# Attention steps placed at one per seven products in a fused attention and MLP kernel

## The diff under test

The distance between two attention steps is set by one number, RATE, in products. Before, it is (9216 + 5632) x 0.88 / 1280 = 10.21 and the steps reach into the down products; after, it is 9216 x 0.98 / 1280 = 7.06 and the last step stands within the gate and up products. All queues that sort by `spos` (TensorE, VectorE, ScalarE and the queue of SyncE) follow.

```diff
@@ -85,7 +85,7 @@
     first = [s == 0 or steps[s - 1][0] != steps[s][0] for s in range(NS)]
     last = [s == NS - 1 or steps[s + 1][0] != steps[s][0] for s in range(NS)]
     end_of = [s for s in range(NS) if last[s]]
-    RATE = (GU + NB * DOWN) * 0.88 / NS
+    RATE = GU * 0.98 / NS
     NSLOT = NS + 2
     spos = [int((s + 1) * RATE) for s in range(NSLOT + 2)]
     masks_to = []
```

## What the kernel has to compute

```python
# x: [2, 8192, 2048]; 16 query heads, 4 key/value heads, head size 128
xn = layernorm(x)
q, k = rope(xn @ Wq), rope(xn @ Wk);  v = xn @ Wv
attn = softmax(causal(q @ k.T * 128**-0.5)) @ v          # per head
shared = (silu(xn @ sh_gate.T) * (xn @ sh_up.T)) @ sh_down.T       # 8192 wide
routed = (silu(xn @ r_gate.T) * (xn @ r_up.T)) @ r_down.T * comb_w  # 1024 wide
out = x + attn @ Wo + shared + routed
```

## Baseline

| What | Value |
|---|---|
| Runs | 5018.85, 5019.87, 5153.98 us |
| Profiled execution: time; span | 5017.89 us; 5016.3 us |
| TensorE busy | 4928.6 us (98%) |
| VectorE busy | 2804.1 us (56%) |
| ScalarE busy | 1729.8 us (34%) |
| Granted TensorE clock | 0.997 to 0.998 of full speed |
| Chain that ended last | TensorE 94%, VectorE 3%, DMA 2% |
| Exponential L1033, mean; tanh L1040 | 986 ns; 596 ns |
| Sum L866, mean; mask L852 | 1054 ns; 291 ns |
| Gate and up evacuation L895, L905 | 685 ns; 686 ns |
| Fold L873, cast L877, difference L879 | 692 ns; 427 ns; 692 ns |
| Reciprocal L885 | 3353 ns |

### Profiler output for the unedited kernel

How to read it: one execution, slowest core, us unless ns; L and a number is a source line. 1 busy time by engine, 2 the same in 40 slices (tenths; PEclk the granted TensorE clock), 3 DMA queues, 4 the chain that set the end, 5 groups by cost and what they waited for, 6 DMA issues and landing times.

```text
span 5016.3 us, 75203 instructions; the slowest of 8 cores (5005.2 to 5016.3 us)
## 1 busy us (share of the span) xinstructions
PE 4928.6 (98%) x24456; PEld 2312.5 (46%) x24456; DVE 2804.1 (56%) x3801; ACT 1729.8 (34%) x1899; POOL 76.8 (2%) x148
## 2 busy tenths in 40 slices
PE   7999999999999999999999999999999999999999
PEld 3555444444444444444444444444444444444444
DVE  6776576676666666665666556666444445444000
ACT  5665001333333333333443343433333333333000
POOL 0000000000000000000000000000000000000000
PEclk9999999999999999999999999999999999999999
DMA  8665543565554555545553333334655755755664
GB/s 249 208 203 168 161 96 76 117 140 118 114 136 112 134 119 124 126 111 122 121 119 97 95 88 96 86 95 148 191 180 177 250 178 184 249 176 168 214 183 146
DMA packets 288088, 736.80 MB, mean 147 GB/s; under 512 B 60768, under 2 KB 122464, under 8 KB 244448
## 3 DMA queue, kind: packets, MB, share of 16 engines
q1 hardware_dynamic: 266976, 597.76, 38.3%
q0 software_dynamic: 20736, 134.23, 15.4%
HBM read 769.62 MB, written 142.61 MB: 182 GB/s over the span
## 4 chain that ended last, share of the span: by engine, by line
PE 94%; DVE 3%; DMA 2%; issue 1%; ACT 1%; DVEq 0%; SPq 0%; ACTq 0%
PE bank L707 24%; PE bank L686 19%; PE bank L676 19%; PE bank L641 9%; PE bank L626 9%; PE bank L535 4%; PE bank L547 4%; PE bank L597 2%; PE bank L518 1%; DMA q_d<-qst 1%; DVE rinv L885 1%; DMA xbuf<-xb 0%; DMA kv_d<-kvt 0%; DVE t L759 0%; DVE t L758 0%
## 5 line engine op out<-in xcount | busy, mean ns | idle before, releaser
L1033 ACT ACTIVATE esb<-bank,c_shift 128x1024 bf16<-128x1024 f32 (+3 forms) x1280 | 1262.2, 986 | 2282.9 <-PE bank L626 1751.4
L866 DVE TENSOR_TENSOR acc<-acc,esb 128x1024 f32<-128x1024 f32 (+3 forms) x1216 | 1281.8, 1054 | 654.9 <-ACT esb L1033 587.7
L707 PE MATMUL bank<-slot,ring 128*128 128x512 bf16 x5632 | 1277.7, 379 | 0.0
L686 PE MATMUL bank<-xn,ring 128*128 128x512 bf16 x4608 | 1114.2, 380 | 0.0
L676 PE MATMUL bank<-xn,ring 128*128 128x512 bf16 x4608 | 1111.5, 379 | 0.0
L707 PEld LDWEIGHTS bank<-slot,ring 128*128 128x128 bf16 x5632 | 550.1, 98 | 651.2
L641 PE MATMUL bank<-esb,kvr 128*128 128x512 bf16 (+3 forms) x2560 | 679.6, 347 | 24.9 <-DVE esb L852 24.9
L686 PEld LDWEIGHTS bank<-xn,ring 128*128 128x128 bf16 x4608 | 450.0, 98 | 519.4 <-issue 5.2
L676 PEld LDWEIGHTS bank<-xn,ring 128*128 128x128 bf16 x4608 | 448.9, 98 | 513.6 <-issue 0.7
L626 PE MATMUL bank<-qt,kvr 128*128 128x512 bf16 (+3 forms) x2560 | 679.6, 347 | 1.9 <-DVE qst L762 1.8
L626 PEld LDWEIGHTS bank<-qt,kvr 128*128 128x128 bf16 x2560 | 250.5, 98 | 304.7 <-issue 3.3
(11 more groups left out here) (65 smaller groups left out, 1626.8 us busy)
## 6 DMA issues: line engine op xcount, KB each, us to landing
kvr<-kv_d SPq DMA_DIRECT2D x640, 256.0 KB, 3.7
ring<-wdo_b SPq DMA_DIRECT2D x122, 1024.0 KB, 5.9
ring<-wgu POOLq DMA_DIRECT2D x72, 1024.0 KB, 10.9
xbuf<-xb SPq DMA_DIRECT2D x64, 1024.0 KB, 7.7
ring<-wdo_b SPq DMA_DIRECT2D x61, 768.0 KB, 5.1
slot<-act_d SPq DMA_DIRECT2D x44, 1024.0 KB, 13.7
act_d<-ao SPq DMA_DIRECT2D x288, 128.0 KB, 3.0
wdo_b<-wdo POOLq DMA_DIRECT2D x32, 1024.0 KB, 16.5
```

Source lines behind the costliest of these rows:

```text
L686: mm = e.matmul(psU, ring[w % NRING][:, D + c * 128:D + (c + 1) * 128], xn[blk][:, c * 512:(c + 1) * 512], start=(c == 0), stop=(c == NCH ...
L707: mm = e.matmul(psG[j % 2], ring[w % NRING][:, (i - lo_c) * 128:(i - lo_c + 1) * 128], slots[g % NSLOTS][:, (i % 8) * 512:(i % 8) * 512 + ...
L866: e.tensor_tensor(pair(acc, a), pair(acc, a), pair(esb[s % 3], a), ADD).then_inc(s_sum, 1)
L1033: e.activation(pair(esb[s % 3], a), view(psS, c0, [(512, 2), (1, 512 - c0)]), AF.Exp, bias=c_shift[:, :], scale=SCALE).then_inc(s_exp, 1)
```

## Forecast, written ahead of the run

It took TensorE to bound the stage where the change acts. From 5020 us it added 35 for block 0 and 19 for blocks 1 to 3, making 5074; it predicted 5070 us, range 5030 to 5105.

## On the chip

Slower: a run takes 1.3% more time than it did.

| | Before | After |
|---|---|---|
| Runs shown | 5018.46, 5018.85, 5019.87 us | 5074.13, 5074.40, 5075.85, 5110.35 us |
| Ratio, 95% interval | 1 | 1.0129 [1.0075, 1.0183] |

The account below looks back on a forecast made before the run.

Parts of the forecast that it names:

- two terms for attention, 35 and 19 us: Added TensorE waits: 35 us more than before in block 0, and 19 us in blocks 1 to 3.
- Two waits per unit in block 0: Block 0, 16 units: 2.7 us behind the reciprocal plus 1 us at the fold, about 60 us, 35 more than before.
- the slack carried into it: Block 0, reciprocal wait: slack carried in falls by 0.67 us, as much as the step that hides the queue shortens.
- The prediction's cross-check: Block 0: VectorE's load per unit, near 18.6 us with gaps, exceeds TensorE's 16.9, said to agree with the waits.
- The reciprocal as the heart of it: Block 0: the mask wait comes from the 3.35 us reciprocal; with work behind it, 5.9 us stand ahead of the mask.
- Blocks 1 to 3 at 0.4 us per unit, 19 us: Row sums and masks where gate and up evacuations collide, VectorE below 85%: 48 x 0.4 = 19 us.
- The attention-free tail gets longer, at the same pace: Tail without attention: TensorE keeps 0.214 us per instruction, from 1,923 in 412 us, so nothing is earned there.

## Review

### Why the prediction was nearly right in its total, and where a step of it failed

**The main cause.** Half of the loss, 28 of 56 us, arises in block 0, where every attention step is masked. With only block 0's steps moved from one behind 10.2 products to one behind 7.06, the kernel took 5047.1 us instead of 5019. VectorE runs its queue in order, and per unit the reciprocal with normalisation and a sum, and later the fold of the sums, stand ahead of a mask that TensorE needs: one whose exponential ended at 1017.56 us started at 1020.22 us. The step that hides them became shorter by 3.15 products, so TensorE's wait for the mask there rose from 24.7 to 43.3 us, and the granted clock fell at some of the longest waits, which cost 6.8 us more on the core that was read. The rest is blocks 1 to 3, about 15 us, and the attention-free down products, 8 to 14 us by core. Together 51 to 57 us, for 56 measured. What the kernel takes with the masks ahead of the reciprocal in that queue was not measured.

**Direction right, total close, partly by luck.** The forecast was 5070 us by a sum of 5020 + 35 + 19 = 5074 us, within 2% and slower. The runs took 5074 to 5076 us, with one at 5110 us, and the ratio was 1.0129 [1.0075, 1.0183] (1.011 by medians), where the forecast says 1.010. Luck is in the agreement of the sum: its two terms for attention, 35 and 19 us, measured 28 and 15, and the down products, which it put at nothing, cost 8 to 14 us. Inside the 28 us two errors offset each other as well: the waits were put too high and the clock was left out.

**Two waits per unit in block 0: right in mechanism, the term mis-sized.** The prediction reckoned 2.7 us behind the reciprocal and 1 us behind the fold, 35 us more wait than before in all. The trace shows both waits, at 2.2 and 0.6 us per unit, and 18.6 us more wait in the block. The first wait was 1.6 us before, not 1.3, and it rose by 0.67 us, the amount by which one step became shorter; the prediction took that amount twice, once for the step and once for the slack carried into it, and the second share did not show. The block still costs 28 us, because the lower clock (6.8 us) and the time hidden in 13 more waits (an estimate of 2.1 us) come on top; the sum had counted neither. The prediction's cross-check, that VectorE's load per unit would exceed TensorE's, is not borne out: VectorE is busy 248 of 325 us in block 0. The waits arise from the order in its queue, at a load of 76%.

**The reciprocal as the heart of it: only in part.** It causes the long waits before and after the change alike. With the division replaced by a copy the kernels took 4992 us without the change and 5034.8 us with it: the change still costs 43 of 56 us. These 43 us hold the down products, blocks 1 to 3, and some 10 us of additional short waits for the mask in block 0, mostly behind the fold, which the closer steps expose without a reciprocal.

**Blocks 1 to 3 at 0.4 us per unit, 19 us: about right.** With these blocks alone dense, and the activations of the later blocks not reloaded, the kernel took 5033.9 us, some 15 above before (its ratio, 1.0016 [0.9992, 1.0041], does not exclude zero, but in the traces the stage from the first gate product to the last down product is 14 us longer on each of four cores). In the changed kernel the waits at the row sums, absent before but for 0.2 us, are there: 3.1 us and 1.4 us more without a named releaser. Some 4 of the 14 us stand in no visible wait, and their cause stays open.

**"The attention-free tail gets longer, at the same pace": this step failed.** It put this term at nothing, with the pace read from the last 416 us of the kernel before. That stretch is all but free of attention and has one block switch in it, the point where the down products go on to the next block of tokens, which it passes without a wait; the two earlier switches were padded by attention steps. Without them one output column takes 19 instead of 26 us, the reload of 11 MB of activations fills the DMA engines (share 1.00, 334 GB/s), the weights come late at two of three switches (9 us on core 3), and the clock falls at each of the two. Why the third switch passes is not shown. With the reload left out the down products took 1215.4 instead of 1229.8 us on that core, and 8 to 13 us less on three others. The attention steps had been slack for the DMA queue, and the prediction looked for slack on VectorE alone.

### What to carry to other kernels

Moving the work threaded between the products of a saturated TensorE bought nothing here, and its spacing was the time that hid the longest run of another engine's in-order queue. Before closing such a spacing up, find that run (in the kernel before, 5.9 us from the start of the reciprocal to the mask) and compare it with the new step. Look also at what the moved work was hiding in the stretch that it leaves: the transfer burst that passed at 26 us per column made TensorE wait at 19. A pace read from one undisturbed stretch holds only for stretches with the same traffic.

### What the runs showed of the hardware

A long wait of TensorE can cost more than its idle time. In the changed kernel, core 3, six waits of 2.4 to 5.2 us went with a stretch at the 1.2 GHz level that cost about another 1.7 us (three times) or 3.4 us (three times); not every such wait did, as the one of 3.45 us at 1042 us shows, with a granted clock of 1.00 around it. With the reciprocal replaced by a copy in the changed kernel the waits for the mask were at most 1.2 us, and on cores 0 to 3 no such loss showed behind them in block 0. And TensorE's idle time in the profile understates each wait by an estimated 0.16 us, since a product is shown as 0.379 us long while products start 0.216 us apart: 39 waits hide 6 us in this way.
